# Position scores of a relative attention: added in PSUM by column-tiled fp32 matmuls in place of a skew through DRAM

## The edit

The position scores are no longer made, stored and read back. The projected positions (128 x 288 with 16 zeros on either side) are stored once (147 KB) and read back as `rel_shifts`: for each of the 8 channels of a head, 16 copies shifted by one element each, in 128 partitions (8 loads, 2.2 MB in all). The queries come as `q_rows`, each channel in 16 partitions, by fp32 matmuls with a repeated weight matrix; multiplied with a mask that keeps one of 16 partitions per query, they become `q_low` and `q_up`, the weights of 32-column tiles in which a block of 16 queries is filled and the other 16 columns are zeros. One fp32 matmul with such a tile adds the shifted scores of 16 queries, below or above the diagonal, to the scores that already stand in PSUM. The softmax then works by rows of queries: maximum, exponential with the maximum as bias, then transposes of the probabilities and a copy to SBUF. The maximum's turn, the transposed scores and the sum on VectorE are gone from this attention. The two last weight loads (`in_y`, `w12`) follow the loads of the positions.

```diff
@@ sync @@
+            sp.wait_ge(S["rel_ready"], 1)
+            sp.dma_start(rel_rows, rel_pad[:, :]).then_inc(S["rel_stored"], 16)
+            sp.wait_ge(S["rel_stored"], 16)
+            for d in range(HD):
+
+                rows_of = bass.AP(rel_rows.tensor, d * ROWS_REL + 1, [[1, PAD], [HD * ROWS_REL, H], [1, WINDOW]])
+                sp.dma_start(rel_shifts[PAD * d:PAD * d + PAD, :, :], rows_of).then_inc(S["shifts_in"], 16)
...
-            places = [(u, g) for u in range(QT) for g in range(G)]
-            for i, place in enumerate(places):
-                store(*place)
-                if i:
-                    load(*places[i - 1])
-            load(*places[-1])
@@ tensor @@
+            def content(s, p):
+
+                u, g = divmod(s, G)
+                for j in (2 * p, 2 * p + 1):
+                    pe.matmul(ps[:, 2 * (s % 2) + p, (j % 2) * T:(j % 2) * T + T], q_stack[:, CROSS0, u, g, :],
+                              k_stack[K_CROSS0][:, j, g, :], start=j == 2 * p, stop=False)
+
+            def below(s, j, c, blk, stop=False):
+
+                u, g = divmod(s, G)
+                b, h = 8 * HALVES[u] + 2 * c + blk, HG * g + j
+                first, n = T - 1 - PAD * b, PAD * b + PAD
+                o = ps[2 * PAD * c:2 * PAD * c + 2 * PAD, 2 * (s % 2) + j // 2, (j % 2) * T:(j % 2) * T + n]
+                return pe.matmul(o, q_low[:, h, c, PAD * blk:PAD * blk + 2 * PAD], rel_shifts[:, h, first:first + n],
+                                 start=False, stop=stop, tile_position=(0, 2 * PAD * c))
+
+            def above(s, j, c, blk, stop=False):
...
+                first = PAD * b + 2
+                o = ps[2 * PAD * c:2 * PAD * c + 2 * PAD, 2 * (s % 2) + j // 2, (j % 2) * T + first:(j % 2) * T + T]
+                return pe.matmul(o, q_up[:, h, c, PAD * blk:PAD * blk + 2 * PAD], rel_shifts[:, h, 0:T - first],
+                                 start=False, stop=stop, tile_position=(0, 2 * PAD * c))
+
+            def cross_scores(s):
...
+                for p in range(2):
+                    if s >= 2:
+                        pe.wait_ge(S["soft"], HG * (s - 2) + 2 * p + 2)
+                    content(s, p)
...
+                    for j in (2 * p, 2 * p + 1):
+                        for blk in range(2):
+                            for turn in range(2):
+                                for c in range(4):
+                                    part = below if (c + turn) % 2 == 0 else above
+                                    last = part(s, j, c, blk, j % 2 == 1 and blk == 1 and turn == 1)
+                    last.then_inc(S["scores"], 1)
...
+            def query_rows(u, g):
+
+                pe.wait_ge(S["wqx_rows"], 1)
+                bank = MISC if u else ROWS_BANKS[g]
+                for j in range(HG):
+                    h = HG * g + j
+                    last = pe.matmul(ps[:, bank, j * HALF:j * HALF + HALF],
+                                     wqx_rows[:, h, :, :].rearrange("p d r -> p (d r)"),
+                                     yT[:, 0, u, :], start=True, stop=True)
+                last.then_inc(S["q_rows_turned"], 1)
@@ scalar @@
+            def row_exps(s):
+
+                if s >= 2:
+                    act.wait_ge(S["probs_turned"], 2 * (s - 2) + 2)
+                for j in range(HG):
+                    if j % 2 == 0:
+                        act.wait_ge(S["row_max"], 2 * s + j // 2 + 1)
+                    act.activation(row_probs[:, s % 2, j, :], ps[:, 2 * (s % 2) + j // 2, (j % 2) * T:(j % 2) * T + T],
+                                   ACT.Exp, bias=neg_max[:, s, j:j + 1]).then_inc(S["soft"], 1)
@@ the slots of the cross attention, tensor @@
+                if s + 1 < SLOTS:
+                    cross_scores(s + 1)
...
+                if s:
+                    pe.wait_ge(S["v_ready"], 2)
+                    weighted(CROSS0, s - 1)
...
+                turn_probs(s)
@@ vector @@
+            def row_maxima(s):
+                for p in range(2):
+                    dve.wait_ge(S["scores"], 2 * slot(CROSS0, s) + p + 1)
+                    dve.tensor_reduce(neg_max[:, s, 2 * p:2 * p + 2],
+                                      ps[:, 2 * (s % 2) + p, :].rearrange("p (j c) -> p j c", j=2), AX, ALU.max, negate=True
+                                      ).then_inc(S["row_max"], 1)
...
+                for to, src in spread_parts(u, g, True):
+                    dve.tensor_tensor(to, src, spread_mask, ALU.mult).then_inc(S["q_low"], 1)
```

More of the change, by code:

```diff
@@ L33 @@
 SLOTS = QT * G
-SKEW = T + 1
+PAD = 16
+ROWS_REL = PAD + T + PAD
+WINDOW = T + PAD
+PAIR = 3 * PAD
 LN_EPS = 1e-5
@@ L108, in decoder @@
         ident16 = c16[:, 16, :]
[L109 to L112, removed]
+        COLUMNS = [128, 4, 4, 2, PAD, 4, H, H, HC * 4, 9]
+        columns = sb("columns", [128, sum(COLUMNS)])
+        ends = np.cumsum(COLUMNS).tolist()
+        ident, head_mask, head_ones, q_adds, shift_mask, cols_x, bq_rows, rr_rows, conv_cols, ema_cols = (
             columns[:, lo:hi] for lo, hi in zip([0] + ends, ends))
@@ L236, in slot, with turned, place, spread_parts @@
             return n * SLOTS + s
[L239 to L247, removed]
-        def stacked(i, u, g):
-            return u + 1 + (u > 0 or g > 0) if i >= 2 else u + 1
+        def turned(n, s):
+            return s + (SLOTS if n == CROSS1 else 0)
+        def place(u, g):
+            return G * u + g
+        W_BANKS = (MISC, 0, 1)
+        ROWS_BANKS, QUERY_BANKS = (0, 2, 3, SHIFT_BANK), (1, MISC)
+        def stacked(i, u, g):
+            return u + 1 + (u > 0 or g > 0) if i == 2 else u + 1
+        def spread_parts(u, g, lower):
+            to, first = (q_low, HALF * HALVES[u]) if lower else (q_up, HALF * HALVES[u] + 1)
+            heads = slice(HG * g, HG * g + HG)
+            for i in range(2):
+                lo = first + PAD * i
+                src = q_rows[:, heads, lo:lo + HALF].rearrange("p h (c k) -> p h c k", k=2 * PAD)
+                yield to[:, heads, :, 2 * PAD * i:2 * PAD * i + PAD], src[:, :, :, 0:PAD]
         def heads_bank(n, u, g=0):
             if u and g == G - 1:
-                return MISC
+                return SHIFT_BANK if n == CROSS0 else MISC
             return 1 if u and n == CROSS1 else TAIL
@@ L270, in _ @@
                     (w_ffn[:, :], a["w_ffn"], "ld_f0"), (rows[:, :], a["rows"], "ld_rows"),
-                    (bo_all[:, :], a["L0_xattn_bo"].to_broadcast((128, D)), "ld_bo"),
-                    (in_y[:, :], a["in_y"], "ld_y"), (w12[:, :, :], a["w12"], "ld_f1")):
+                    (bo_all[:, :], a["L0_xattn_bo"].to_broadcast((128, D)), "ld_bo")):
                 sp.dma_start(t, src).then_inc(S[loaded], 16)
[L276 to L294, removed]
-            places = [(u, g) for u in range(QT) for g in range(G)]
-            for i, place in enumerate(places):
-                store(*place)
-                if i:
-                    load(*places[i - 1])
-            load(*places[-1])
+            sp.wait_ge(S["rel_ready"], 1)
[4 more added lines that the diff above has]
+                sp.dma_start(rel_shifts[PAD * d:PAD * d + PAD, :, :], rows_of).then_inc(S["shifts_in"], 16)
+            for t, src, loaded in ((in_y[:, :], a["in_y"], "ld_y"), (w12[:, :, :], a["w12"], "ld_f1")):
+                sp.dma_start(t, src).then_inc(S[loaded], 16)
             sp.wait_ge(S["y"], norm(5, QT - 1) + 1)
@@ L356, in _, with spread_up @@
             key_stack(K_SELF, 1)
-            key_stack(K_REL, 0)
-            key_stack(K_REL, 1)
-            key_stack(K_CROSS0, 0)
-            root(0, 0)
-            key_stack(K_CROSS0, 1)
+            pool.tensor_tensor(qp_bias[:, :], bq_rows, rr_rows, ALU.add).then_inc(S["qp_sum"], 1)
+            pool.wait_ge(S["qp_sum"], 1)
+            pool.wait_ge(S["mask_ready"], 1)
+            pool.tensor_scalar(qp_bias[:, :], qp_bias[:, :], qx_scale[:, :], None, ALU.mult).then_inc(S["qp_ready"], 1)
+            pool.wait_ge(S["qx_ready"], 1)
+            pool.tensor_copy(wqx_rows[:, :, :, :].rearrange("p h d r -> p (h d) r"),
+                             wqx_scaled[:, :].unsqueeze(2).to_broadcast((128, D, PAD))).then_inc(S["wqx_rows"], 1)
+            key_stack(K_CROSS0, 0)
+            def spread_up(u, g):
+                pool.wait_ge(S["q_rows"], place(u, g) + 1)
+                if u:
+                    pool.wait_ge(S["scores"], 2 * slot(CROSS0, g) + 2)
+                for to, src in spread_parts(u, g, False):
+                    pool.tensor_tensor(to, src, spread_mask, ALU.mult).then_inc(S["q_up"], 1)
             pool.wait_ge(S["e_exp"], 1)
@@ L400, in _ @@
             key_stack(K_CROSS1, 1)
-            for g in range(G):
-                pool.wait_ge(S[f"x2_stored1{g}"], 16)
+            pool.wait_ge(S["scores"], 2 * slot(CROSS1, 0))
             for col in (0, T + 1):
@@ L474, in scores @@
                 pe.wait_ge(S[f"k{i}_stack{g // 2}"], HG)
-                turns = 1 if n == CROSS0 else 2
```

(256 more changed lines are left out.)

237 lines of the change are left out of this document (118 added, 119 removed).

## The computation

```python
def rel_shift(x):
    b, h, q, k = x.shape
    x = jnp.pad(x, ((0, 0), (0, 0), (0, 0), (1, 0)))
    x = x.reshape(b, h, k + 1, q)[:, :, 1:, :].reshape(b, h, q, k)
    return x
...
scores1 = jnp.einsum('bhqd,bhkd->bhqk', q + r_w_bias[None, :, None, :], k)
rel = (pos_enc[0, :kL] @ Wk + bk).reshape(kL, H, hd).transpose(1, 0, 2)
scores2 = jnp.einsum('bhqd,hkd->bhqk', q + r_r_bias[None, :, None, :], rel)
scores2 = rel_shift(scores2)
scores = (scores1 + scores2) / scale
scores = jnp.where(mask == 1, jnp.float32(-1000000000.0), scores)
attn = jax.nn.softmax(scores, axis=-1)
out = jnp.einsum('bhqk,bhkd->bhqd', attn, v)
```

## Where the time went without the edit

| | before |
|---|---|
| median of 3 runs (lowest to highest) | 174.4 us (173.48 to 177.22) |
| span of the profiled execution, slowest core (all cores) | 169.8 us (163.8 to 169.8) |
| PE matmul busy, share of the span | 127.2 us, 75% |
| DVE / ACT / POOL busy | 98.6 / 74.2 / 60.1 us |
| DMA 12.00 MB; HBM read / written | 7.44 / 4.34 MB |
| share of the chain that ended last | DMA 33%, PE 26%, DVE 26% |

### Profiler output for the unedited kernel

How to read it: one execution, slowest core, us unless ns; L and a number is a source line. 1 busy time by engine, 2 the same in 40 slices (tenths; PEclk the granted TensorE clock), 3 DMA queues, 4 the chain that set the end, 5 groups by cost and what they waited for, 6 DMA issues and landing times.

```text
span 169.8 us, 3277 instructions; the slowest of 8 cores (163.8 to 169.8 us)
## 1 busy us (share of the span) xinstructions
PE 127.2 (75%) x1196; PEld 85.2 (50%) x1196; DVE 98.6 (58%) x309; ACT 74.2 (44%) x172; POOL 60.1 (35%) x93
## 2 busy tenths in 40 slices
PE   6659799979903829907959989686998699977840
PEld 1547477657603618505648855344335587733420
DVE  0056983787503341503344758895796986479962
ACT  3126667686410625510433462141115478749440
POOL 7006991298700500320000101294811396116401
PEclk9978999999995675985896999996599999999997
DMA  6887000008969995989976000000000000000001
GB/s 105 152 267 236 5 4 4 2 0 129 85 100 208 202 161 114 209 119 162 190 142 173 6 0 0 0 0 4 0 0 0 0 6 0 6 0 0 4 0 31
DMA packets 10306, 12.00 MB, mean 71 GB/s; under 512 B 433, under 2 KB 9522, under 8 KB 10290
## 3 DMA queue, kind: packets, MB, share of 16 engines
q1 hardware_dynamic: 10290, 11.79, 36.8%
HBM read 7.44 MB, written 4.34 MB: 69 GB/s over the span
## 4 chain that ended last, share of the span: by engine, by line
DMA 33%; PE 26%; DVE 26%; issue 5%; ACT 4%; POOL 2%; SPq 1%; POOLq 0%; DVEq 0%; ACTq 0%
DMA scores_x<-padded 24%; PE ps L540 5%; DMA c<-dram_c 5%; DVE max_parts L1265 5%; DMA rel<-scores_x 4%; PE ps L524 4%; PE ps L483 3%; PE ps L512 2%; POOL rstd L351 2%; DVE y L1296 1%; DVE rel L1576 1%; PE ps L494 1%; PE ps L548 1%; DVE padded L1522 1%; ACT padded L1186 1%
## 5 line engine op out<-in xcount | busy, mean ns | idle before, releaser
L983 ACT ACTIVATE probs<-ps 128x512 f32<-128x512 f32 x48 | 26.2, 596 | 11.8 <-PE ps L524 11.7
L1256 DVE CUSTOM_DVE_ANT_0 rel_sum<-rel,ps 128x256 f32<-128x256 f32 x32 | 11.6, 418 | 32.3 <-DMA rel<-scores_x 31.2
L330 POOL TENSOR_SCALAR k_stack<-k_all,columns 128x512 f16<-128x512 f16 x28 | 22.7, 824 | 12.4 <-ACT k_all L954 12.4
L351 POOL TENSOR_TENSOR rstd<-var_eps,mhalf 128x1 f32<-128x1 f32 (+1 forms) x11 | 6.3, 572 | 56.9 <-DVE var_eps L1280 49.7
L579 PE MATMUL ps<-k_all 128*128 128x512 f16 x89 | 24.7, 421 | 1.2 <-DVE k_all L1385 1.2
L483 PE MATMUL ps<-k_stack,q_stack 128*128 128x256 f16 x96 | 16.5, 293 | 11.4 <-DVE neg_max L1256 11.3
L1265 DVE TENSOR_REDUCE max_parts<-ps 128x4 f16<-128x1024 f32 x16 | 19.0, 1224 | 3.6 <-PE ps L483 3.6
L973 ACT ACTIVATE q_max<-ps,columns 128x128 f16<-128x128 f32 x16 | 5.9, 367 | 27.1 <-PE ps L496 27.1
L512 PE MATMUL ps<-columns,rel 128*128 128x128 f32 x64 | 11.9, 348 | 7.3 <-issue 7.3
L524 PE MATMUL ps<-q_max,k_stack 128*128 128x128 f16 x192 | 16.7, 231 | 0.1
L540 PE MATMUL ps<-probs,v_aug 128*32 128x128 f32 x384 | 16.0, 287 | 0.9 <-ACT probs L983 0.9
(11 more groups left out here) (251 smaller groups left out, 238.2 us busy)
## 6 DMA issues: line engine op xcount, KB each, us to landing
scores_x<-padded SPq DMA_DIRECT2D x8, 514.0 KB, 13.0
rel<-scores_x SPq DMA_DIRECT2D x8, 512.0 KB, 8.1
c<-dram_c SPq DMA_DIRECT2D x1, 608.0 KB, 8.8
w_ffn<-dram_w_ffn SPq DMA_DIRECT2D x1, 560.0 KB, 9.8
in_x<-dram_in_x SPq DMA_DIRECT2D x1, 512.0 KB, 10.3
w<-dram_w SPq DMA_DIRECT2D x1, 512.0 KB, 9.6
in_a<-dram_in_a SPq DMA_DIRECT2D x1, 320.0 KB, 3.4
in_y<-dram_in_y SPq DMA_DIRECT2D x1, 256.0 KB, 9.1
```

The costliest lines, as they stand in the source:

```text
L330: pool.tensor_scalar(k_stack[i][:, j, 2 * b:2 * b + 2, :], k_all[:, i % 2, 2 * b:2 * b + 2, :], head_mask[:, j:j + 1], head_ones[:, j:j + ...
L351: pool.tensor_tensor(rstd[:, k, u:u + n], var_eps[:, k, u:u + n], mhalf[:, 0:n], ALU.pow).then_inc(S["rstd"], n)
L983: act.activation(probs[:, u, h:h + 2, :, :].rearrange("p h c t -> p (h c t)"), ps[:, SHIFT_BANK + p, :], ACT.Exp).then_inc(S["exp"], 1)
L1256: dve.tensor_tensor_reduce(rel_sum[:, j % 2, :], rel[:, u, HG * g + j, :], ps[:, j // 2, (j % 2) * T:(j % 2) * T + T], 1.0, -3.0e38, ALU.a ...
```

## Expected

TensorE was to bound the stage: eight slots of 7.7 us, 61 us from near 40 us, plus 3 us behind, end near 104 instead of 99.2 us; less 1 us in self attention, net about 4 slower: 178 us, 80% range 168 to 191.

## Measured

The kernel now needs 14.3% more time.

The kernel after took 197.99 us (median of 4 runs, 197.03 to 208.5) against 173.94 us for the kernel before in the same runs: a ratio of 1.143 (95% interval 1.129 to 1.157), 24 us slower. The ratios leave out runs like the one of 208.5 us, in which half of the cores had a lower granted clock, and so differ a little from the quotients of the medians. The span of the profiled execution went from 169.8 to 196.4 us. The forecast was 178 us, with 168 to 191 as its range.

What follows compares the result with a forecast made beforehand.

Steps and rivals of the forecast that it cites:

- the new loads would cost nothing: Cross attention: one round trip of projected positions needs nothing of the self attention, should land before the queries exist.
- the opposite case: Cross attention: tiles overlap perfectly, TensorE keeps full clock; 6.4 us a slot, stage ends at 94, time 168 us; faster 0.24.
- the forecast's sum: Cross attention: TensorE's work of 7.7 us a slot, 61 us for eight, from near 40 to near 104 us.
- the term that was too dear: Each slot: 64 column-tiled fp32 position matmuls of 135 columns on average, four side by side, take 4.8 us.
- the rest of the slots: Each slot: content scores and drain 0.6, transposes 1.0, weighted sum 0.57, repeated queries and weight turns 0.7 us.
- The forecast's dearer case: Position matmuls of a slot: each quartet lasts as long as its longest tile, some 7 us.
- The round trip: Position scores through DRAM: kernel waits for it between 38.8 and 87.3 us; the change removes it.
- the direction: Whole kernel: net about 4 us slower; slower by over 2% was given 0.49.
- The self attention, where 1 us was to be gained: Self attention: loses the position key stacks on GpSimd and their selections, 1 us gained.

Runs made afterwards that it cites:

- both edits: Kernel after, with the shifted-position loads sent two at a time and GpSimd spreading the last two query groups before rounding the third weight part: 180.64 us, ratio 1.042.

## Afterwards

### Why the prediction was wrong

The change replaces a round trip of the position scores through DRAM by TensorE work in the cross attention of layer 0. The measured outcome, 24 us slower, comes in the main from two new waits of TensorE, with the half clock that follows each: 7.75 us for its own instructions, which queue behind the new loads, and 6.0 us for GpSimd. With both taken away the kernel took 180.64 us instead of 197.99, so they are 17.4 of the 24 us. The forecast of 178 us had neither.

- **The step that failed: the new loads would cost nothing, since they need nothing of the self attention and land before the queries exist.** They did land in time, and TensorE never waited for their data. But eight loads of 272 KB, sent at once with two weight loads behind them, kept the DMA engines busy from about 20 to 40 us, and TensorE's next block of instructions began to move at 32.74 us instead of 23.12. The engine stood still from 28.66 us for 7.75 us, between two matmuls with no wait between them, and went on 1.8 us after the block had landed. With the loads sent two at a time the block began to move at 25.98 us (all three on the slowest core), the pause was 0.08 us and the kernel took 188.36 us, 9.6 less. That the block is TensorE's shows in the number of such blocks: 10 before, 17 after, and 13 when the position matmuls of every second head are left out. The Trainium skill (Runtime: NRT & Kernel Launch, Instruction fetch mechanics) says that an engine fetches its instructions in 16 KiB blocks over a DMA queue of its own, and that crossing a block boundary is mostly hidden. The 0.02 MB packets agree with the first; for this one of the 17 blocks the second did not hold, and the measurement decides.

- **The step that was missing: GpSimd's order.** The forecast added up the slots as TensorE's work alone. GpSimd had to mask the last two groups of queries, but its program had the rounding of the third weight part in front, which waits for VectorE, which does that part only behind its copy in slot 4. TensorE waited 6.0 us ahead of slot 6 and then ran at a granted clock of 0.56. With the two pieces of GpSimd's work exchanged the kernel took 188.91 us, 9.1 less.

- **The half clock.** The forecast mentioned the clock for the opposite case only, that the engine would keep full speed. Each wait cost more than its length: taking away the 6.0 us wait gave back 9.1 us, the 7.75 us pause 9.6. The clock explains the difference, by an estimate from the windows: behind the wait TensorE was busy for all of 6.50 us at 0.56, which is 2.9 us of full-speed work lost; behind the pause it was busy for 5.58 us at 0.50, 2.8 lost. With the waits themselves that makes 8.9 and 10.5 us, against the 9.1 and 9.6 measured.

- **The slots were priced near enough, by two errors that cancel.** The traces of the slowest cores against the forecast's sum, in us from the start of the span. The stage is the 8 slots of the cross attention and ends with the last weighted sum:

| | first position scores | end of the stage | rest of the span |
|---|---|---|---|
| before | | 99.2 us | 70.6 us |
| forecast | 40 | 104 | not changed |
| after | 53.3 | 121.4 | 75.0 |
| after, both waits gone | 43.2 | 103.7 | 75.0 |

Without the two waits the stage ended at 103.7 us, where 104 was forecast. It began 3.2 us later than the sum had it; in the trace the repeated queries for all four groups, about 1 us of TensorE a group, and their masks stand ahead of it. The slots took 60.6 us instead of 64, and the term that was too dear is the position matmuls: 4.8 us a slot in the sum, 0.95 a head or 3.8 us a slot measured. So the rest of the slots was too cheap, 30.2 us for all eight where the sum had 25.6; a part of that is the granted clock of 0.58 from 42 to 50 us. The forecast's dearer case, that four tiles side by side last as long as the longest, 7 us a slot, did not come true. The measured 0.95 us is that of full overlap: four matmuls of 128 columns on the whole array, for the repeated queries, take 0.96 us at the least, so 16 of 135 columns one after another would be 4.05 us by that pace, and a quarter of it 1.0 (an estimate). The Trainium skill (TensorEngine Tiling (Array Packing), Key Properties) says that tiles load weights and multiply independently. With columns from 14 to 256 side by side, this case's 0.95 us for 16 matmuls of 135 columns on average agrees.

- **Not in the sum: the rest of the span, 4.4 us longer** (75.0 against 70.6), with and without the two waits; over all eight cores it was 70.2 to 71.3 us before and 74.2 to 75.0 after. Before, VectorE did the first half's residual (`total`) and normalisation (`y`) ahead of the last weighted sum at 98.58 us:

```profile
95.07 0.29 DVE L1456 TENSOR_TENSOR total<-ps,y_bo 128x128 f32<-128x128 f32 x1
96.75 0.35 DVE L1296 TENSOR_SCALAR y<-total,mv,rstd 128x128 f32<-128x128 f32 x1 [0.66 <-POOL rstd L351]
```

After, VectorE has its last copy of probabilities in front of them, the last weighted sum starts at 120.81 us, and TensorE then waits 3.2 us for that half's quantised input (`q_rows`):

```profile
120.02 0.69 DVE L1309 COPY probs<-ps 128x512 f32<-128x512 f32 x1 [2.66 <-PE ps L594]
120.62 0.28 DVE L1512 TENSOR_TENSOR total<-ps,y_bo 128x128 f32<-128x128 f32 x1
120.81 0.64 PE L613 MATMUL ps<-probs,v_aug 128*32 128x128 f32 x16 [0.68 <-ACT probs L1046]
122.30 0.35 DVE L1359 TENSOR_SCALAR y<-total,mv,rstd 128x128 f32<-128x128 f32 x1 [0.66 <-POOL rstd L358]
```

This was read from the traces and not isolated by a run.

- **What held.** The round trip left the chain, and the direction was slower. The self attention, where 1 us was to be gained, became shorter once the pause is gone: from the first matmul on the load of `c` to the projection of the queries it is 23.8 us before and 22.2 after, as the median of the eight cores. On the slowest cores it is 23.3 and 23.2, and the projection's earlier start there (32.75 instead of 33.80 us) comes from that load, which landed 1 us earlier, and not from the change. That TensorE bounds the stage is shown by leaving out the position matmuls of every second head: the time fell by 14.1 us, to 166.54, below the kernel before.

So even without the two waits the trade does not pay here: 180.64 us against 174.01. Some 30 us of position matmuls (8 slots of 3.8) and eight groups of repeated queries of about 1 us fill the whole time that the DMA wait had left idle: the stage ends 4.5 us later than before, and the rest of the span is 4.4 us longer.

### What to carry to other kernels

A burst of loads is not free just because nobody waits for its data: here TensorE's instructions came over the same DMA engines, in 17 blocks. A pause marked "issue" between two instructions with no wait between them in the program, with such a block landing shortly before its end, is the sign to look for. The mark alone is not: the kernel before has 7.3 us of "issue" ahead of the transposes of `rel`, where the program waits for a load. Sending the loads two at a time was enough here. When a wait for DMA is replaced by matmuls, sum the matmuls first against the idle time, and then read every other engine's program in order, since an old piece of work in front of a new operand can cost more than the operand.

### What the runs showed of the hardware

- TensorE's instruction block began to move at 18.6 to 25.1 us (all cores) in the kernel before, at 30.0 to 33.4 us behind loads in flight that took 13.1 us each, and at 19.2 to 26.0 us with two in flight (5.2 us each).
- TensorE went on 1.6 to 1.9 us after that block had landed, on all eight cores.
- Column tiles of unlike length (14 to 256 fp32 columns) overlapped fully, with long and short in turns in each column group: 0.95 us for 16 matmuls, 59 ns each.
- In the kernel with both edits the granted clock was still 0.58 from 42 to 50 us, although TensorE was busy for 6.48 of the 8 us before and all of these 8.
